# ScalarE weights the gathered blocks during the recurrence, and VectorE only sums them

## What was changed

In the recurrence stage ScalarE gets a new function that multiplies each of the 36 blocks of a unit, in place, by its weight: one activation (Copy with a scale per partition) of 128x32 for each block. It works two runs behind its own dA, and ends the stage with whatever units of the plan are left. VectorE then waits for ScalarE's semaphore in place of the gather's, and only sums. In all other stages VectorE multiplies and sums as before.

```diff
--- before.py
+++ after.py
@@ -98,10 +98,11 @@
         self.bd, self.image, nc = bd, image, bd.nc
         self.sems = bd.gather_sems
         self.gathered = self.sems[0:self.NG]
-        self.prod, self.summed, self.listed = self.sems[self.NG:self.NG + 3]
-        self.stored = self.sems[self.NG + 3:]
+        self.prod, self.summed, self.listed, self.scaled = self.sems[self.NG:self.NG + 4]
+        self.stored = self.sems[self.NG + 4:]
         self.units = PT * G
-        self.begun = self.kept = 0
+        self.begun = self.kept = self.products = 0
+        self.by_act, self.scaled_to = {}, 0
         self.target = 0
 
     def plan(self, units):
@@ -123,19 +124,38 @@
                     bass.IndirectOffsetOnAxis(ap=bd.idx[:, m, g * KP + k:g * KP + k + 1], axis=0))\
                     .then_inc(self.gathered[n % NG], 16)
 
+    def scale(self, act, upto):
+
+        bd, nc = self.bd, self.bd.nc
+        weights = bd.wts[:].rearrange("p n k -> p (n k)")
+        for n in range(self.scaled_to, min(upto, self.units)):
+            gat = bd.gat[n % self.NG]
+            act.wait_ge(self.gathered[n % self.NG], 16 * KP * (n // self.NG + 1))
+            for k in range(KP * 4):
+                block, i = gat[:, k * CG:(k + 1) * CG], n * KP * 4 + k
+                ins = nc.scalar.activation(block, block, ACT.Copy, scale=weights[:, i:i + 1])
+            ins.then_inc(self.scaled, 1)
+            self.by_act[n] = len(self.by_act) + 1
+            self.scaled_to = n + 1
+
     def weigh(self, dve):
 
         bd, nc, n = self.bd, self.bd.nc, self.begun
         m, g = n // G, n % G
         gat = bd.gat[n % self.NG]
-        dve.wait_ge(self.gathered[n % self.NG], 16 * KP * (n // self.NG + 1))
-        v = gat[:].rearrange("p (k c) -> p k c", c=CG)
-        wv = bd.wts[:].rearrange("p n (k a) -> p (n k) a", a=1)[:, n * KP * 4:(n + 1) * KP * 4, :]\
-            .to_broadcast([P, KP * 4, CG])
-        nc.vector.tensor_tensor(v, v, wv, ALU.mult).then_inc(self.prod, 1)
+        if n in self.by_act:
+            dve.wait_ge(self.scaled, self.by_act[n])
+        else:
+            dve.wait_ge(self.gathered[n % self.NG], 16 * KP * (n // self.NG + 1))
+            v = gat[:].rearrange("p (k c) -> p k c", c=CG)
+            wv = bd.wts[:].rearrange("p n (k a) -> p (n k) a", a=1)[:, n * KP * 4:(n + 1) * KP * 4, :]\
+                .to_broadcast([P, KP * 4, CG])
+            nc.vector.tensor_tensor(v, v, wv, ALU.mult).then_inc(self.prod, 1)
+            self.products += 1
         if g == 0 and m >= 2:
             dve.wait_ge(self.stored[m % 2], 16 * (m // 2))
-        dve.wait_ge(self.prod, n + 1)
+        if n not in self.by_act:
+            dve.wait_ge(self.prod, self.products)
         nc.vector.tensor_reduce(bd.dcn[m % 2][:, g * CG:(g + 1) * CG],
                                 gat[:].rearrange("p (k c) -> p c k", c=CG), AX.X, ALU.add).then_inc(self.summed, 1)
         self.begun += 1
@@ -251,7 +271,7 @@
         self.sems = []
         self.held = ExitStack()
         self.stage = 0
-        names = [f"gathered{i}" for i in range(Gather.NG)] + ["gat_prod", "gat_summed", "gat_listed", "dcn_stored0", "dcn_stored1"]
+        names = [f"gathered{i}" for i in range(Gather.NG)] + ["gat_prod", "gat_summed", "gat_listed", "gat_scaled", "dcn_stored0", "dcn_stored1"]
         self.gather_sems = [nc.alloc_semaphore(n) for n in names]
         self.bg = None
         self.share = WITHOUT
@@ -762,6 +782,10 @@
 
             @block.scalar
             def _(act):
+                lead = 2
+                if self.bg:
+                    first, units = self.bg.begun, self.bg.target - self.bg.begun
+                    self.bg.scaled_to = first
                 for u, (k, n, p, t, c, d) in enumerate(runs):
                     if u >= 4:
                         act.wait_ge(scanned, u - 3)
@@ -774,6 +798,10 @@
                         ins = nc.scalar.activation(z[:, j, inner], p.delta[:, t, inner], ACT.Exp,
                                                    scale=self.A[:, p.w, t * NS + s:t * NS + s + 1])
                     ins.then_inc(da_ready, 1)
+                    if self.bg and u >= lead:
+                        self.bg.scale(act, first + units * (u - lead + 1) // len(runs))
+                if self.bg:
+                    self.bg.scale(act, first + units)
 
             @block.vector
             def _(dve):
```

## The computation

```python
# per position: 16 groups of 32 channels, 9 points each, 4 corners per point
samp = (v00 * (1 - wx) + v01 * wx) * (1 - wy) + (v10 * (1 - wx) + v11 * wx) * wy
return jnp.einsum('hwpc,hwp->hwc', samp, m)
...
# layer 0, over the positions of an image
def step(h, inp):
    da, dbx, c = inp
    h = h * da + dbx
    return (h, jnp.einsum('bdn,bn->bd', h, c))
```

## Where the time went without the edit

| | before |
|---|---|
| time, median of 3 runs | 17,337.57 us |
| time of the profiled execution | 17,318.76 us |
| its span | 17,316.9 us |
| VectorE (DVE) busy | 10,037.6 us, 58% |
| ScalarE (ACT) busy | 2,951.9 us, 17% |
| GpSimd (POOL) busy | 9,431.8 us, 54% |
| TensorE (PE) busy | 9,060.2 us, 52% |
| granted TensorE clock, mean | 0.723 of full speed |
| weighting of units on VectorE, 1,024 instructions | 1,385.2 us |
| summing of units on VectorE, 1,024 instructions | 2,155.2 us |

### Its profile

How to read it: one execution, slowest core, us unless ns; L and a number is a source line. 1 busy time by engine, 2 the same in 40 slices (tenths; PEclk the granted TensorE clock), 3 DMA queues, 4 the chain that set the end, 5 groups by cost and what they waited for, 6 DMA issues and landing times. The chain is left out here.

```text
span 17316.9 us, 98381 instructions
## 1 busy us (share of the span) xinstructions
PE 9060.2 (52%) x32544; PEld 4332.6 (25%) x32544; DVE 10037.6 (58%) x9864; ACT 2951.9 (17%) x4725; POOL 9431.8 (54%) x9221
## 2 busy tenths in 40 slices
PE   5754555355634563455525463455454564555557
PEld 3322222122312131222312231222222232222223
DVE  6646845585548745584548655774536855433343
ACT  2322121111212121211211120212102221000001
POOL 0025656666566656665666657565655655555540
PEclk8876777577766776677756776677676786777779
DMA  1021112111121113111221113111211113211110
GB/s 58 8 60 39 46 45 68 55 45 49 51 70 44 52 38 83 41 45 48 61 61 43 50 38 86 39 46 46 68 60 58 43 45 77 70 63 62 62 56 32
DMA packets 890411, 912.95 MB, mean 53 GB/s; under 512 B 692417, under 2 KB 702657, under 8 KB 880642
## 3 DMA queue, kind: packets, MB, share of 16 engines
q0 software_dynamic: 294912, 604.57, 12.3%
q1 hardware_dynamic: 594946, 301.65, 6.1%
HBM read 770.26 MB, written 135.28 MB: 52 GB/s over the span
## 5 line engine op out<-in xcount | busy, mean ns | idle before, releaser
L121 POOL DMA_INDIRECT gat<-corner_tables,idx x9216 | 9431.3, 1023 | 7332.1 <-DVE dcn L139 3394.6
L757 PE MATMUL PS<-hc,ident 128*128 128x512 f32 (+2 forms) x4096 | 2028.4, 656 | 602.9 <-DVE hc L797 375.8
L139 DVE TENSOR_REDUCE dcn<-gat 128x32 f32<-128x1152 f32 x1024 | 2155.2, 2105 | 38.7
L135 DVE TENSOR_TENSOR gat<-gat,wts 128x1152 f32<-128x1152 f32 x1024 | 1385.2, 1353 | 621.4 <-DMA gat<-corner_tables,idx 481.9
L820 DVE TENSOR_TENSOR_SCAN hs<-dA,PS 128x1024 f32<-128x1024 f32 x672 | 1532.2, 2280 | 40.4 <-issue 8.8
L757 PEld LDWEIGHTS PS<-hc,ident 128*128 128x128 f32 x4096 | 1023.8, 283 | 1242.7 <-issue 650.8
L1029 PE MATMUL PS<-ident,E 128*128 128x128 f32 x4096 | 707.6, 318 | 930.4 <-ACT ET L1098 520.1
L1172 DVE COPY ET<-PS 128x512 f32<-128x512 f32 x512 | 348.3, 680 | 1286.3 <-remote 806.1
L1029 PEld LDWEIGHTS PS<-ident,E 128*128 128x128 f32 x4096 | 540.8, 163 | 1252.6 <-issue 1109.6
L1635 PE MATMUL PS<-M,wp 128*32 128x512 f32 x5120 | 676.1, 675 | 314.5 <-DVE wp L1688 155.6
L797 DVE TENSOR_TENSOR hc<-hs,PS 128x1024 f32<-128x1024 f32 x672 | 803.3, 1195 | 24.9 <-remote 18.2
(11 more groups left out here) (241 smaller groups left out, 11474.8 us busy)
## 6 DMA issues: line engine op xcount, KB each, us to landing
gat<-corner_tables,idx POOLq DMA_INDIRECT x9216
corner_tables<-xp SPq DMA_DIRECT2D x1024, 64.0 KB, 2.2
D<-in_dist_dram SPq DMA_DIRECT2D x8, 4096.0 KB, 12.4
wqkv<-in_qkv_w_dram SPq DMA_DIRECT2D x8, 3072.0 KB, 10.1
corner_tables<-gat SPq DMA_DIRECT2D x1, 17280.0 KB, 54.9
X<-in_x_dram SPq DMA_DIRECT2D x32, 512.0 KB, 4.8
w_in<-in_in_w_dram SPq DMA_DIRECT2D x16, 1024.0 KB, 5.2
w_c<-in_c_w_dram SPq DMA_DIRECT2D x16, 1024.0 KB
```

The lines of the kernel that those rows point to most:

```text
L121: nc.gpsimd.indirect_dma_start(bd.gat[n % NG][:, k * 4 * CG:(k + 1) * 4 * CG], None, bd.rows, bass.IndirectOffsetOnAxis(ap=bd.idx[:, m, g ...
L135: nc.vector.tensor_tensor(v, v, wv, ALU.mult).then_inc(self.prod, 1)
L139: nc.vector.tensor_reduce(bd.dcn[m % 2][:, g * CG:(g + 1) * CG], gat[:].rearrange("p (k c) -> p c k", c=CG), AX.X, ALU.add).then_inc(self. ...
L757: mm = nc.tensor.matmul(PS[:, p.ybank(d, h), 0:p.hl], self.ident[:], src[:, j, h * p.hl:(h + 1) * p.hl], start=(c == 0 and j == 0), stop=( ...
```

## A guess before measuring

ScalarE was taken to become the bound: 11.5 us of gathers, 6.5 us and 2 us make 20 us a unit instead of 14, so 314 x 6 = 1,880 us more, 19,200 us, range 17,100 to 23,600.

## Timing with the edit

Slower: a run takes 0.61% more time than it did.

On one chip the changed kernel took 17,450.45 us (median of 10 runs, 17,413.99 to 17,503.57) and the kernel before 17,359.67 us (10 runs, 17,290.49 to 17,370.37). The ratio is 1.0061, with a 95% interval of 1.0046 to 1.0077: slower by a little over half a per cent (the two medians alone give 1.0052). The profiled span went from 17,316.9 to 17,471.3 us, 154.4 us more.

A forecast was written before the change was run, and what follows sets the result against it.

The forecast's parts named there:

- That VectorE sets the pace in the recurrence, and 424 us is the most to be had: Recurrence, seven of eight images: VectorE bounds the stage; 314 weightings of 1.35 us removed give at most 424 us, 16,910 us.
- The strongest rival: Recurrence: slow fetch only at stage start, then activations at 0.24 us, giving 16,950 us; faster by over 0.5% had 0.16.
- That ScalarE's dense stream breaks up while gathers run: Second image's stage: after some 50 activations the last 16 start 0.85 us each, idle for "issue", against 0.24 without gathers.
- That only long dense streams show it: Recurrence: instruction fetch slowed by gathers shows only in long dense streams, which ScalarE becomes with 36 added activations a unit.
- That ScalarE gets 13.5 of its 40 activations during the 11.5 us of a unit's gathers: Recurrence, per unit: the other 26.5 run at 0.24 us while GpSimd waits, 6.5 us; with 2 us of waits, 20 us.

## Looking back

### Why the prediction was right in direction and wrong in size

**The main cause.** With nine gathers a unit the recurrence is not bound by VectorE's work alone, but by idle time that the gathers bring with them on the other engines; the small activations put on ScalarE take 975.8 us of it, and that fills ScalarE up. Two comparisons show it. With the weighting left out on both engines the kernel took only 57 us less (17,140.27 against 17,196.97 us), though 424 us of VectorE's work were gone. And the move to ScalarE, which costs 0.6% as the kernel stands, gains 372 us (12,904.46 against 13,276.69 us) as soon as one gather a unit is left of nine. So the change starts from a gain of about 0.3%, and ends 0.9% above that (1.0061 against 0.9968, each to the kernel before on its own chip), with a ScalarE that is full only because it stands 976 us ahead of its small activations with nothing to wait for. With ScalarE taking every other unit the kernel stayed at the level of the weighting left out (0.9973). That this idle time is instructions arriving late is a reading of it: the profile shows only that nothing it knows of was waited for.

**That VectorE sets the pace in the recurrence, and 424 us is the most to be had: right as a limit, wrong as a reading.** In the second image's stage of the kernel before, VectorE was busy for 522 of 646 us, and the rest was taken for waits that would stay as they are. They grow instead: with the weighting left out, VectorE's idle time ahead of its multiplication of the B broadcast rose from 88 to 132 us in the second image's stage, and the stage shrank by 17 us, not by 62 (and the trace of the kernel before is from a slower chip, so that part of the 17 us can be the chip's). With one gather a unit in place of nine that idle time was 23 us, and moving the weighting to ScalarE shortened the stage by 59 us. The strongest rival, that ScalarE's activations soon flow freely and the kernel takes 16,950 us, rested on the same reading; it needs the thinned gathers.

**That ScalarE's dense stream breaks up while gathers run: right.** In the kernel before, it was seen in 16 activations at the head of a stage, 0.85 us apart, 12 of them after idle time for "issue". In the changed kernel it returns all through the stage (975.8 us of "issue" over the kernel). With the gathers thinned it is 0.0 us. With GpSimd kept as busy by memsets it is 0.0 us as well, so it is the gathers' DMAs or the making of them, and not GpSimd's being busy. That only long dense streams show it was wrong: over the kernel before, ScalarE stands 2,706 us for "issue" ahead of all its work, large instructions too, and 509 us with the gathers thinned.

**That ScalarE gets 13.5 of its 40 activations during the 11.5 us of a unit's gathers, and the other 26.5 only after them, 20 us a unit: this is the term that was mis-sized.** It measured 14.2 us a unit (652.0 us / 46; 27.9 us for a cycle of two units). The slow rate was applied to the whole time in which gathers run. But some 65 activations flow at full rate after most pauses of GpSimd, also while it is gathering again: in one cycle ScalarE's weighting ran from 1908.7 to 1925 us at 0.21 us each, while GpSimd was back from 1911. Only about 9 us of the 27.9 were slow. That so many can flow could be read from the trace of the kernel before: at the head of the stage ScalarE ran 51 activations of 128x63 at full rate, with GpSimd gathering, before the break.

```profile
1457.57 3.90 ACT L774 ACTIVATE dA<-delta,A 128x63 f32<-128x63 f32 x16
1461.48 3.90 ACT L774 ACTIVATE dA<-delta,A 128x63 f32<-128x63 f32 x16
...
1457.47 0.94 POOL L121 DMA_INDIRECT gat<-corner_tables,idx  x1 [0.30 <-issue]
1458.72 0.94 POOL L121 DMA_INDIRECT gat<-corner_tables,idx  x1 [0.30 <-issue]
```

The prediction mentioned them and left them out of the sum. With them, a unit costs ScalarE 11.4 us for its weighting (3,575 us / 314) and about 3 us for dA, which just fills the 14 us that the stage has anyway. That is why the loss is 91 us between the medians and not 1,880 us. The direction came out right for the reason given, a ScalarE that is full, but only just: with half of the units on ScalarE the kernel was 0.3% faster. The measured time lies in the forecast range, close to its low end of 17,100 us.

**Where the loss itself sits.** The seven stages are 117 us longer between their first and last scans, and their ends by another 33 us, as VectorE waits for ScalarE's last units with nothing left to do beside them. That is 151 of 154 us in the profiled spans.

**What stays open.** What in a gather starves the others, its descriptors, its packets or its bytes, was not tried. Nor is it shown whether what comes late are instructions or the signals between engines. VectorE's idle time for "remote" and "issue" falls from 3,037 to 97 us over the kernel when the gathers are thinned, and ScalarE's from 5,242 to 597 us; which engine holds up which within it, the profile does not tell. And thinning the gathers takes 3.9 ms off the kernel, of which the recurrence accounts for about 0.6 ms if its seven stages gain the second image's 89 us each; the rest was not followed by stage.

### What to carry to other kernels

An engine with the highest busy share need not be the bound while its idle time has no name: leave the work out in one run and see what removing it is worth before moving it to another engine. Where indirect DMAs run in the background, count the instructions of a stream and not only its busy time, since here a stream of 0.2 us instructions ran freely for some 65 of them after a pause of the gathers and then at a third to a seventh of the rate. And a rate read at the worst moment of a trace needs the stretch before it too: how much had flowed freely before the break belongs in the sum.

### What the runs showed of the hardware

ScalarE sustains a start every 0.21 us for 128x32 activations with a scale per partition: 36 of them took 7.72 us, with 0.32 us for a single one. The Trainium skill, page "ScalarE: Activation LUTs", section "What ACT_TABLE_LOAD costs", gives about 280 ns + 0.833 ns per element with one per-partition operand and an overlap of about 93 ns between neighbours; an estimate from that page is 214 ns for 32 elements. This case's trace agrees.

With gathers running, a dense stream on ScalarE fell to one instruction per 0.7 or 1.4 us, now and then 2.1 us, after some 50 to 70 instructions, and recovered when the gathers paused. The profile shows 369 packets of instructions with 3.01 MB on one instruction queue in the changed kernel, 85 more than before for 11,000 more instructions, and their share of the DMA engines is 0.1%. With one gather and eight memsets a unit it shows 376 such packets with 3.08 MB, and no idle time ahead of the small activations, so the number of instructions alone does not slow the stream. The Trainium skill, page "Runtime: NRT & Kernel Launch", section "Instruction fetch mechanics", says that an engine's next block of instructions is fetched while the current one executes, and that the cost of this is mostly hidden. With one gather a unit the trace agrees (0.0 us of "issue" ahead of 11,304 activations). With nine it does not, if the 975.8 us of "issue" are the wait for instructions, as this document reads them, and the measurement decides.

GpSimd's memsets of 128x1280, 1.18 us each and 7,872 of them beside everything else, left VectorE's weighting at 1.35 us and its scan at 2.28 us. The kernel with them and one gather a unit took 0.797 of the kernel before, the one with one gather a unit and no memsets 0.773, each on its own chip; none of that lies in the second image's recurrence, which stayed at 554 us.
